# Real score products taken into the last encoder step, with mixing streams shifted against the second half's attention

## The chip, the cores and the metric

The kernel runs on one core of a Trainium2 chip. The metric is device time in microseconds (us), from the start of the program to its end. TensorE does the matmuls, VectorE (DVE) the sums and products that read PSUM or two tensors, ScalarE (ACT) conversions and table functions, GpSimd (POOL) products and sums in SBUF; SyncE (SP) and ACT issue the DMAs. Each engine runs its own instructions in order and waits on semaphores.

## The reference

A recommendation tower of 1024 rows: two encoders (real and imaginary), complex attention over N = 4 positions per head, an interaction, a normalised superposition, a measurement layer and three dense layers. What the change touches is the attention:

```
ar = einsum('bhnd,bhmd->bhnm', qr, kr) + einsum('bhnd,bhmd->bhnm', qi, ki)
ai = einsum('bhnd,bhmd->bhnm', qi, kr) - einsum('bhnd,bhmd->bhnm', qr, ki)
mag = sqrt(ar ** 2 + ai ** 2 + 1e-08) * HD ** (-0.5)
w = softmax(mag, axis=-1)
out_r = einsum('bhnm,bhmd->bhnd', w, vr)
out_i = einsum('bhnm,bhmd->bhnd', w, vi)
attn_r, attn_i = out_r @ Wo_r.T + bo_r, out_i @ Wo_i.T + bo_i
R = attn_r @ int_Wr.T - attn_i @ int_Wi.T
I = attn_r @ int_Wi.T + attn_i @ int_Wr.T
```

The kernel forms three products per pair of positions, real x real, imaginary x imaginary and (qr+qi) x (kr-ki), and gets ar and ai from them.

## The kernel before

All matmuls are fp32, done as three products of a high and a low part (w_hi, w_lo and a_hi, a_lo). The rows are worked in two halves of 512, each of BT = 4 tiles of 128. There are four encoder steps (half 0 real, half 0 imaginary, half 1 real, half 1 imaginary). A step is a first layer of four column blocks m, a normalisation, a second layer of four blocks n, and twelve blocks w, n that make q, k and v (w = 0, 1, 2). Weights come in "quads" of four chunks: raw holds one quad, SP loads chunk j of a quad once ACT has converted chunk j of the quad before (which waits until TensorE has used that slot), so SP runs about one quad ahead. Quads 0 to 11 of a step are the rest of the first layer, 12 to 27 the second layer (16 to 19 for n = 1, 24 to 27 for n = 3), 28 to 30 are q, k, v.

The attention of half 0 runs during steps 2 and 3, two tiles i0, i1 in each; that of half 1 runs during streams(0), the mixing of half 0. A tile's attention has four groups g of two heads. For each, SP loads q and k (`item_qk`), DVE forms products and reduces them (`scores`, L1641 and L1645); a softmax per tile, in which ACT takes a root and an exponential (`softmax`), gives weights in sm; then SP loads v into vv (`item_v`), POOL forms eight weighted sums (`value`: products into pv, two halving sums, the last into ao), and SP stores ao (`item_out`). vv and ao are single buffers, so the load of one group's v stands in SP's queue right behind the store of the group before, which waits for POOL. Everything that SP issues behind that store waits too, weights included.

streams(0) has four streams n, each with transposes of at_in, six products from four quads, and results that ACT and DVE put into rstage. Behind them dense(0) runs eight quads of a dense layer, whose low parts (w_lo from raw, L662) POOL makes; in POOL's queue they stand behind all value groups. In streams 1 to 3 POOL does three groups of the tile before and DVE (`own`) the fourth; the four groups of tile 3 are DVE's, behind the streams. ACT loads the attention of half 1 (`at_load(1, 0)`) ahead of the last dense quad, once all of it is stored. streams(1) then mixes half 1.

A stream on DVE is laid out by:

```
            def attention(n, values):
                def first():
                    scores(n + BT, 0, n * 2 + 0)
...
                def then():
                    for g in (2, 3):
                        scores(n + BT, g, n * 2 + 1)
                    if values:
                        own(n + (BT - 1), n - 1, G - 1, n + (BT + 1))
                    softmax(n + BT, n * 3 + BT * G, n + 1)
```

Of the kernel before, what the change touches and what calls it, by code (L numbers as in the profile page):

```python
# [30 lines left out]
F32 = mybir.dt.float32  # L31
# [7 lines left out]
P = 128  # L39
# [7 lines left out]
KD = D // P  # L47
# [26 lines left out]
EARLY_QUADS = 28  # L74

# [35 lines left out]
def build(nc, enc_w, xs, enc_rows, enc_cols, wo, int_w, post_w, top1, top2, mix_cols, post_row,  # L111
          ids, tables, y):
    ctx = ExitStack()
    with ctx:
# [76 lines left out]
        w_lo = place("w_lo", [P, RING, 512], F32R)  # L191
        gf = place("gf", [P, 2, HALF], F32)
        rows = place("rows", [P, HID], F32)
# [52 lines left out]
        qk2_loaded = sem("qk2_loaded")  # L246
        products = sem("products")
# [58 lines left out]
        def _(sp):  # L306
# [39 lines left out]
            def mix_qk(n, g):  # L346

                item_qk(2, n, g, n + BT, (qk, qk2)[g % 2], (qk_loaded, qk2_loaded)[g % 2], 2)
# [81 lines left out]
            for e in range(2):  # L430
# [14 lines left out]
                item_qk(0, i0, 0, i0)  # L445
                step_start(c0, 1, e, 3)
# [7 lines left out]
                for q, it, g in ((4, i0, 1), (5, i0, 2), (8, i0, 3), (9, i1, 0)):  # L454
                    quads_to(q)
                    item_qk(0, it, g, it)
                quads_to(13)
                item_v(0, i0, 0)
                item_qk(0, i1, 1, i1)
                quads_to(17)  # L460
                item_out(0, i0, 0, i0 * G + 0)
                item_v(0, i0, 1)
                quads_to(21)
                item_qk(0, i1, 2, i1)
                item_out(0, i0, 1, i0 * G + 1)
                item_v(0, i0, 2)
                quads_to(22)
                item_qk(0, i1, 3, i1)
                quads_to(25)
                item_out(0, i0, 2, i0 * G + 2)  # L470
                item_v(0, i0, 3)
                quads_to(29)
                item_out(0, i0, 3, i0 * G + 3)
                item_v(0, i1, 0)
                quads_to(30)
                for g in range(2):
                    item_out(0, i1, g, i1 * G + g)
                    item_v(0, i1, g + 1)
                quads_to(31)
                item_out(0, i1, 2, i1 * G + 2)  # L480
                item_v(0, i1, 3)
                item_out(0, i1, 3, i1 * G + 3)

# [41 lines left out]
            def own_v(k, bt, g, buffer=0, back=0):  # L525


                if back is not None:
                    sp.wait_ge(own_done, k + 1 - back)
                for c in range(2):  # L530
                    sp.dma_start(vv2[buffer][:, c, :, :], heads_of(qkv[2 + c, 2, :, bt], g))\
                        .then_inc(own_loaded[buffer], 16)

            def own_out(k, bt, g, buffer=0):
                sp.wait_ge(own_done, k + 2)
                for c in range(2):
                    sp.dma_start(heads_of(att[1, c, :, bt], g), ao2[buffer][:, c, :, :])\
                        .then_inc(own_stored[buffer], 16)
# [10 lines left out]
            def mix_stream(n, values, last=False):  # L549
                k = n * 3 + (BT * G - 3)  # L550
                mix_qk(n, 1)
                if values:
                    item_v(2, n - 1, 0)
                mix_quads(0, n, (0, 1) if values else (1,))
                mix_qk(n, 2)
                mix_quads(0, n, (2,), 0, 2)
                if values:
                    item_out(1, n - 1, 0, k)
                    item_v(2, n - 1, 1)
                    store_ri(0, n - 1)  # L560
                    own_v(n - 1, n - 1, 3)
                mix_quads(0, n, (2,), 2, 4)
                mix_quads(0, n, (3,), 0, 1)
                mix_qk(n, 3)
                mix_quads(0, n, (3,), 1, 3)
                if values:
                    item_out(1, n - 1, 1, k + 1)
                    item_v(2, n - 1, 2)
                mix_quads(0, n, (3,), 3, 4)
                if not last:  # L570
                    mix_qk(n + 1, 0)
                if values:
                    item_out(1, n - 1, 2, k + 2)
                    own_out(n - 1, n - 1, 3)
# [5 lines left out]
            item_qk(2, 0, 0, BT)  # L580
            mix_stream(0, False)
            with sp.Fori(1, N - 1) as n:
                mix_stream(n, True)
            mix_stream(N - 1, True, True)

            own = BT - 1
            own_v(own, BT - 1, 0, 1, None)
            own_v(own + 1, BT - 1, 1, 0, 1)
            for g in range(G):
                dense_quads(0, 2 * g, 2 * g + 2)  # L590
                if g == 0:
                    store_ri(0, N - 1)
                own_out(own + g, BT - 1, g, 1 - g % 2)
                if g + 2 < G:
                    own_v(own + g + 2, BT - 1, g + 2, 1 - g % 2, 1)
# [5 lines left out]
            for i, count in enumerate((own + G // 2, G // 2)):  # L601
                sp.wait_ge(own_stored[i], 32 * count + 32)
# [42 lines left out]
        def _(pool):  # L645
# [45 lines left out]
            def value(it, g, r, k=None):  # L691
# [19 lines left out]
            def values(it, g, k=None):  # L711
                for r in range(8):
                    value(it, g, r, k)
# [1434 lines left out]
```

## Time and profile before

| | us |
|---|---|
| median of 3 runs (lowest, highest) | 3246.93 (3245.07, 3248.66) |
| the profiled execution, device time | 3240.02 |
| its span in the trace | 3238.2 |
| TensorE busy | 2931.9 (91% of the span) |
| VectorE busy | 1409.2 (44%) |
| GpSimd busy | 1327.1 (41%) |
| ScalarE busy | 960.0 (30%) |

Busy shares are averages over stages with different limits; the rows further down are from single stages. Times in them are us from the start of the span. The mean granted clock of TensorE was 0.956 of full speed (full speed is 2.4 GHz).

### The profile page before, as it was taken

To read this page: it belongs to the slowest core of one execution; us is meant where nothing else is said; L and a number is where in the kernel's file an instruction comes from. 1 tells how busy PE (TensorE), PEld (TensorE's weight loads), DVE (VectorE), ACT (ScalarE), POOL (GpSimd) and SP (SyncE) were. 2 spreads that over 40 slices of the span, in tenths; PEclk is the share of its full clock that TensorE was granted. 3 is DMA by queue.
4 is the path that set the end of the run, shared out by engine and by line. 5 is a ranking of instruction groups with operands and counts; after the bars stand their busy time and mean duration, and the time that the engine had idled before them with its cause. 6 is when DMAs were issued, how large, how long until landed. Compare 5 with 4: busy or idle time off the path is not lost.

```text
span 3238.2 us, 37944 instructions
## 1 busy us (share of the span) xinstructions
PE 2931.9 (91%) x12768; PEld 2380.1 (73%) x12768; DVE 1409.2 (44%) x1602; ACT 960.0 (30%) x1550; POOL 1327.1 (41%) x1232
## 2 busy tenths in 40 slices
PE   9989999989999989999998999786856698989998
PEld 7878887878887768788777788665644577776676
DVE  0130121031021664412265622587879586755615
ACT  3253212244312224310325220221222334334224
POOL 7545426545525013444202546026655244444200
PEclk9999999999999999999999999998877899999999
DMA  8868757867756776765876765655654755554221
GB/s 268 246 188 249 228 177 246 247 201 235 238 176 225 233 222 176 234 183 184 269 218 177 233 200 175 217 178 162 210 169 149 249 185 179 190 155 142 75 84 46
DMA packets 450407, 632.98 MB, mean 195 GB/s; under 512 B 41537, under 2 KB 182849, under 8 KB 449730
## 3 DMA queue, kind: packets, MB, share of 16 engines
q1 hardware_dynamic: 340928, 433.69, 43.7%
q10 hardware_dynamic: 108290, 197.11, 18.7%
q8 instruction: 93, 1.52, 0.2%
q0 software_dynamic: 1024, 0.07, 0.1%
q14 instruction: 72, 0.59, 0.1%
HBM read 454.00 MB, written 176.72 MB: 195 GB/s over the span
## 4 chain that ended last, share of the span: by engine, by line
PE 59%; DVE 11%; DMA 9%; POOL 8%; issue 8%; SPq 3%; ACT 2%; ACTq 0%; POOLq 0%; DVEq 0%
PE ps L1294 19%; PE ps L1295 18%; PE ps L1296 18%; DVE prod L1641 4%; DVE dots L1645 3%; DMA raw<-enc_w 2%; DMA qk<-qkv_scratch 2%; POOL pv L703 2%; DMA w_lo<-late_lo_scratch 2%; POOL w_lo L662 1%; DMA vv<-qkv_scratch 1%; POOL pv L707 1%; POOL a_lo L662 1%; SPq L343 1%; PE ps L1319 1%
## 5 line engine op out<-in xcount | busy, mean ns | idle before, releaser
L881 ACT ACTIVATE w_hi<-raw 128x512 fp32r<-128x512 f32 x780 | 485.9, 630 | 1472.3 <-PE ps L1296 1036.1
L1294 PE MATMUL ps<-w_hi,a_hi 128*128 128x512 f32 x1568 | 623.7, 398 | 67.6 <-ACT w_hi L881 42.7
L1294 PE MATMUL ps<-a_hi,w_hi 128*128 128x512 f32 x1456 | 584.5, 401 | 65.8 <-DVE a_lo L1598 32.3
L1295 PE MATMUL ps<-w_lo,a_hi 128*128 128x512 f32 x1568 | 618.6, 395 | 0.0
L1296 PE MATMUL ps<-w_hi,a_lo 128*128 128x512 f32 x1568 | 617.9, 394 | 0.0
L703 POOL TENSOR_TENSOR pv<-sm,vv 128x512 f32<-128x512 f32 x200 | 257.2, 1286 | 779.5 <-DMA vv<-qkv_scratch 765.8
L1295 PE MATMUL ps<-a_lo,w_hi 128*128 128x512 f32 x1456 | 574.2, 394 | 0.0
L1296 PE MATMUL ps<-a_hi,w_lo 128*128 128x512 f32 x1456 | 574.0, 394 | 0.0
L662 POOL TENSOR_TENSOR w_lo<-raw,w_hi 128x512 fp32r<-128x512 f32 x312 | 406.5, 1304 | 396.9 <-ACT w_hi L881 396.1
L1294 PEld LDWEIGHTS ps<-w_hi,a_hi 128*128 128x128 f32 x1568 | 299.6, 191 | 145.0 <-issue 43.5
L1294 PEld LDWEIGHTS ps<-a_hi,w_hi 128*128 128x128 f32 x1456 | 278.2, 191 | 129.6 <-issue 43.3
L1296 PEld LDWEIGHTS ps<-w_hi,a_lo 128*128 128x128 f32 x1568 | 299.4, 191 | 63.5
L1295 PEld LDWEIGHTS ps<-w_lo,a_hi 128*128 128x128 f32 x1568 | 299.9, 191 | 61.7
L1296 PEld LDWEIGHTS ps<-a_hi,w_lo 128*128 128x128 f32 x1456 | 277.9, 191 | 60.0
L1295 PEld LDWEIGHTS ps<-a_lo,w_hi 128*128 128x128 f32 x1456 | 278.7, 191 | 57.1 <-issue 1.0
L1294 PE MATMUL ps<-w_hi,s_hi 128*128 128x512 f32 x768 | 298.8, 389 | 0.0
L1295 PE MATMUL ps<-w_lo,s_hi 128*128 128x512 f32 x768 | 298.8, 389 | 0.0
L1296 PE MATMUL ps<-w_hi,s_lo 128*128 128x512 f32 x768 | 298.7, 389 | 0.0
L1748 DVE TENSOR_TENSOR stage<-ps,rows 128x512 f32<-128x512 f32 x192 | 119.2, 683 | 396.7 <-PE ps L1296 396.7
L1641 DVE TENSOR_TENSOR prod<-qk 128x1536 f32<-128x1536 f32 x128 | 240.8, 1881 | 4.4
L1690 DVE TENSOR_TENSOR hid<-ps,rows 128x512 f32<-128x512 f32 x64 | 39.7, 682 | 431.9 <-PE ps L1296 431.9
L1645 DVE TENSOR_REDUCE dots<-prod 128x24 f32<-128x1536 f32 x128 | 224.4, 1753 | 4.4
(159 smaller groups left out, 3026.1 us busy)
## 6 DMA issues: line engine op xcount, KB each, us to landing
raw<-enc_w SPq DMA_DIRECT2D x560, 256.0 KB, 3.5
enc_lo_scratch<-w_lo SPq DMA_DIRECT2D x280, 256.0 KB, 3.6
w_lo<-enc_lo_scratch ACTq DMA_DIRECT2D x280, 256.0 KB, 3.0
qkv_scratch<-stage ACTq DMA_DIRECT2D x192, 256.0 KB, 2.4
w_lo<-late_lo_scratch ACTq DMA_DIRECT2D x184, 256.0 KB, 3.2
qk<-qkv_scratch SPq DMA_DIRECT2D x128, 256.0 KB, 5.5
raw<-xs SPq DMA_DIRECT2D x96, 256.0 KB, 3.8
late_lo_scratch<-pre_lo SPq DMA_DIRECT2D x72, 256.0 KB, 3.5
```

The source lines that it names most:

```text
L343: sp.dma_start(buffer[:, w, c, :, :], heads_of(qkv[t0 + c, w, :, bt], g))\
L662: pool.tensor_tensor(lo, raw[:, j, 0:width], hi.bitcast(F32), ALU.subtract)\
L703: pool.tensor_tensor(pv[:, :].rearrange("p (a d) -> p a d", d=HD), sm[:, 4, N * g + n, :, None].broadcast_to([P, 8, HD]), vv[:, c].rearran ...
L707: pool.tensor_tensor(pv2[:, :], pv[:, 0:2 * P], pv[:, 2 * P:4 * P], ALU.add).then_inc(pv_step, 1)
L881: act.activation(dst, raw[:, j, 0:width], ACT.Identity).then_inc(hi_done, 1)
L1294: pe.matmul(out, lh, rh, start=start, stop=False)
L1295: pe.matmul(out, lh, rl, start=False, stop=False)
L1296: return pe.matmul(out, ll, rh, start=False, stop=stop)
L1641: dve.tensor_tensor(prod[:, :].rearrange("p (x m d) -> p x m d", x=3, m=N), Q[:, :, n:n + 1, :].broadcast_to([P, 3, N, P]), K, ALU.mult)\
L1645: dve.tensor_reduce(dots[:, g, n, :, :].rearrange("p x m -> p (x m)"), prod[:, :].rearrange("p (a d) -> p a d", d=HD), AX_X, ALU.add)\
L1690: dve.tensor_tensor(hid[:, b, m * 512:(m + 1) * 512], bank(s, b), rows[:, m * 512:(m + 1) * 512], ALU.add).then_inc(bank_free[s], 1)
L1748: dve.tensor_tensor(stage[:, b, :], bank(s, b), rows[:, D * w:D * (w + 1)], ALU.add).then_inc(bank_free[s], 1)
```

## The change

Three things change, and with them the order of loads.

1. In step 3 q and k of half 1's real part are already stored. `r_scores` forms all real x real products there (16 items, a tile and a group each) into dots_r; `late_scores` later forms only the other two products, 1024 wide instead of 1536.
2. The attention of half 1 is shifted against the streams: groups 0 and 1 of tile 0 are done in step 3 behind the v blocks n = 0 and 1, and stream n does groups 2 and 3 of tile n and groups 0 and 1 of tile n + 1.
3. Weights of half 1 are kept per tile in wts. No `own` runs inside a stream any more; POOL does 3, 3, 3, 2 groups of the four tiles and DVE the other five (`OWN`) behind the streams. Loops over streams are written out.

```
+OWN = [(0, 3), (1, 3), (2, 3), (3, 3), (3, 2)]
+POOL_GROUPS = [3, 3, 3, 2]
+R_AHEAD = {2: range(0, 6), 3: range(6, 8)}
...
+            def r_qk(i):
+
+                if i < 3:
+                    sp.wait_ge(products, BT * (G * N) + N)
+                else:
+                    sp.wait_ge(r_products, 2 * (i - 3) + 2)
+                for w in range(2):
+                    sp.dma_start(qk[:, w, i % 3, :, :], heads_of(qkv[2, w, :, i // G], i % G))\
+                        .then_inc(r_loaded[i % 3], 16)
...
+                quads_to(17)
+                out_v(i0, 2, i0, 3)
+                quads_to(19)
+                out_v(i0, 3, i1, 0)
+                item_qk(0, i1, 2, i1)
...
+                out_v(i1, 0, i1, 1)
+                quads_to(28)
+                r_loads(3, 5)
...
+                out_v(i1, 1, i1, 2)
+                r_loads(5, 8)
                 quads_to(30)
...
+                out_v(i1, 2, i1, 3)
+                r_loads(8, 12)
                 quads_to(31)
...
+            def late_out(tile, g):
+                item_out(1, tile, g, BT * G + 3 * tile + g)
+
+            def mix_stream(n):
+                last = n == N - 1
+                mix_quads(0, n, (1,))
+                if n:
                     store_ri(0, n - 1)
...
+            for tile in range(BT):
+                for g in range(POOL_GROUPS[tile]):
+                    values(tile + BT, g, BT * G + 3 * tile + g, wts[:, tile])
...
-                    quads(0, 11)
+                    quads(0, 10)
                     softmax(tiles[0])
...
+                        elif last:
+                            for i in R_AHEAD[n]:
+                                r_scores(i)
...
+                        if last and w < 2:
+                            r_scores(2 * N + N * w + n)
+                        elif last and n < 2:
+                            late_scores(0, n)
...
                 def then():
...
+                    late_magnitude(n)
+                    if not last:
+                        late_scores(n + 1, 0)
+                    late_weights(n)
```

Where `out_v(it, g, nit, ng)` is `item_out` of one group and `item_v` of the next, and `r_loads` issues `r_qk` in step 3 alone.

**SP, last encoder step.** From the load of q and k for the last group of tile i1 (qk) to the first weights of the mixing (raw<-wo); att_scratch<-ao is the store of a group, vv the load of the next. Before:

```order
L343 DMA qk<-qkv_scratch 128x4x128 x4
L316 DMA raw<-enc_w 128x512 x12
L358 DMA att_scratch<-ao 128x4x128 x2
L352 DMA vv<-qkv_scratch 128x4x128 x2
L316 DMA raw<-enc_w 128x512 x16
L358 DMA att_scratch<-ao 128x4x128 x2
L352 DMA vv<-qkv_scratch 128x4x128 x2
L316 DMA raw<-enc_w 128x512 x4
L358 DMA att_scratch<-ao 128x4x128 x2
L352 DMA vv<-qkv_scratch 128x4x128 x2
```

And now, from the first loads for the real products on (the rows of qk at L370 are these loads):

```order
L370 DMA qk<-qkv_scratch 128x4x128 x6
L326 DMA raw<-enc_w 128x512 x12
L381 DMA att_scratch<-ao 128x4x128 x2
L375 DMA vv<-qkv_scratch 128x4x128 x2
L326 DMA raw<-enc_w 128x512 x4
L370 DMA qk<-qkv_scratch 128x4x128 x4
L326 DMA raw<-enc_w 128x512 x4
L381 DMA att_scratch<-ao 128x4x128 x2
L375 DMA vv<-qkv_scratch 128x4x128 x2
L370 DMA qk<-qkv_scratch 128x4x128 x6
L326 DMA raw<-enc_w 128x512 x4
L381 DMA att_scratch<-ao 128x4x128 x2
```

The loads for the real products stand in the queue behind stores that wait for POOL.

**DVE, last encoder step, second layer.** From the weights of tile i1 (sm) on; s_lo are the low parts of a block n, which free its banks. Before:

```order
L1674 TENSOR_TENSOR sm<-sm,mx 128x128
L1726 REGISTER_ALU
L1600 SCALAR_TENSOR_TENSOR s_lo<-ps,cols,s_hi 128x512
L1726 REGISTER_ALU
L1600 SCALAR_TENSOR_TENSOR s_lo<-ps,cols,s_hi 128x512
```

Now:

```order
L1777 TENSOR_TENSOR sm<-sm,mx 128x128
L1647 SCALAR_TENSOR_TENSOR s_lo<-ps,cols,s_hi 128x512 x4
L1704 TENSOR_TENSOR prod<-qk 128x1536
L1709 TENSOR_REDUCE dots_r<-prod 128x24
L1704 TENSOR_TENSOR prod<-qk 128x512
L1709 TENSOR_REDUCE dots_r<-prod 128x8
```

Before, the low parts of n = 2 were followed by those of n = 3. An item of r_scores is the last four rows; six items now stand between the two, two behind the low parts of n = 3, and one behind the sums (stage) of each of the eight q and k blocks.

**SP, a mixing stream.** Around the store of a group and the load of the next (ISA and REGISTER_ALU are waits and addresses). Before, in the loop over streams:

```order
L316 ISA
L316 DMA raw<-int_w 128x512
L314 REGISTER_ALU
L316 ISA
L316 DMA raw<-int_w 128x512
L356 ISA
L358 ISA
L358 DMA att_scratch<-ao 128x4x128
L358 ISA
L358 DMA att_scratch<-ao 128x4x128
L352 ISA
L352 DMA vv<-qkv_scratch 128x4x128
```

Now, the second of the four streams:

```order
L381 DMA att_scratch<-ao 128x4x128 x2
L375 DMA vv<-qkv_scratch 128x4x128 x2
L353 DMA qk_63<-qkv_scratch 128x4x128 x4
L326 DMA raw<-wo 128x512 x4
L552 DMA ri_scratch<-rstage 128x4x512
L554 DMA ri_scratch<-rstage 128x4x512
L326 DMA raw<-int_w 128x512 x4
L353 DMA qk<-qkv_scratch 128x4x128 x4
L381 DMA att_scratch<-ao 128x4x128 x2
L375 DMA vv<-qkv_scratch 128x4x128 x2
```

Before, half of the third quad (int_w) of a stream stood ahead of the store of a tile's group 0, and the second quad (wo) well ahead of it; now that store stands ahead of the second quad, and those of groups 1 and 2 ahead of the last quad and of the next stream's first.

## Rows read from the trace of the kernel before

**Rows 1.** Windows by stage: last encoder step, streams 0 and 1, dense(0).

```profile
core 0: us, PE busy (x) PEld busy (x) DVE busy (x) ACT busy (x) POOL busy (x), PEclk, DMA share, GB/s
1541.00:2060.00 519.00, 486.48 (x2149) 399.66 (x2147) 218.11 (x236) 134.66 (x211) 173.26 (x204) 0.98 0.67 207
2060.00:2144.00 84.00, 72.89 (x320) 59.80 (x320) 77.04 (x71) 24.00 (x40) 0.00 (x0) 0.95 0.66 204
2144.00:2259.00 115.00, 78.19 (x320) 63.54 (x320) 97.14 (x80) 25.84 (x44) 72.09 (x72) 0.84 0.57 176
...
2496.00:2581.00 85.00, 54.82 (x192) 41.27 (x192) 49.88 (x34) 24.37 (x37) 23.11 (x17) 0.82 0.83 269
```

**Rows 2.** Timeline of TensorE: start, us, what; idle before it and releaser.

```profile
2259.07 6.11 PE L1319 MATMUL ps<-ident,at_in 128*128 128x128 f32 x30 [19.89 <-DVE rstage L1808]
...
2496.34 0.76 PE L1294 MATMUL ps<-w_hi 128*128 128x512 f32 x1 [25.17 <-POOL w_lo L662]
...
2570.18 0.80 PE L1294 MATMUL ps<-w_hi 128*128 128x512 f32 x1 [16.11 <-DMA w_lo<-late_lo_scratch]
```

**Rows 3.** Groups of instructions on DVE, 2060 to 2496: count, busy us, mean ns.

```profile
L1641 DVE TENSOR_TENSOR prod<-qk 128x1536 f32<-128x1536 f32 x64 | 122.2, 1910 | 2.2
L1645 DVE TENSOR_REDUCE dots<-prod 128x24 f32<-128x1536 f32 x64 | 112.2, 1753 | 2.2
L1780 DVE TENSOR_REDUCE ao<-prod 128x256 f32<-128x1024 f32 x14 | 26.8, 1912 | 0.5
...
L1778 DVE TENSOR_TENSOR prod<-sm,vv 128x1024 f32<-128x1024 f32 x14 | 19.0, 1356 | 0.4
```

**Rows 4.** Timeline of POOL: first instructions of values, and the last of streams(0).

```profile
1917.21 1.04 POOL L703 TENSOR_TENSOR pv<-sm,vv 128x512 f32<-128x512 f32 x1 [23.93 <-DMA vv<-qkv_scratch]
...
1919.69 1.04 POOL L703 TENSOR_TENSOR pv<-sm,vv 128x512 f32<-128x512 f32 x1
...
2146.61 1.04 POOL L703 TENSOR_TENSOR pv<-sm,vv 128x512 f32<-128x512 f32 x1 [126.75 <-DMA vv<-qkv_scratch]
...
2159.58 2.44 POOL L703 TENSOR_TENSOR pv<-sm,vv 128x512 f32<-128x512 f32 x1
...
2163.45 2.44 POOL L703 TENSOR_TENSOR pv<-sm,vv 128x512 f32<-128x512 f32 x1
...
2479.74 0.45 POOL L709 TENSOR_TENSOR ao<-pv 128x128 f32<-128x128 f32 x1
```

**Rows 5.** Groups of instructions on POOL, 2040 to 2490: count, busy us, mean ns, idle before.

```profile
L703 POOL TENSOR_TENSOR pv<-sm,vv 128x512 f32<-128x512 f32 x72 | 112.1, 1557 | 229.3 <-DMA vv<-qkv_scratch 224.3
```

**Rows 6.** Timelines of SP and POOL between two groups in stream 1.

```profile
2212.43 0.99 SPq L358 DMA_DIRECT2D att_scratch<-ao  x2
...
2219.98 1.04 POOL L703 TENSOR_TENSOR pv<-sm,vv 128x512 f32<-128x512 f32 x1 [7.71 <-DMA vv<-qkv_scratch]
```

**Rows 7.** Timelines of the last encoder step (DVE, POOL, ACT, PE), and one landing from the chain.

```profile
1703.56 0.29 DVE L1674 TENSOR_TENSOR sm<-sm,mx 128x128 f32<-128x128 f32 x1
...
1784.78 1.04 POOL L703 TENSOR_TENSOR pv<-sm,vv 128x512 f32<-128x512 f32 x1 [46.51 <-DMA vv<-qkv_scratch]
...
1808.37 1.04 POOL L703 TENSOR_TENSOR pv<-sm,vv 128x512 f32<-128x512 f32 x1
...
1809.34 0.63 ACT L881 ACTIVATE w_hi<-raw 128x512 fp32r<-128x512 f32 x1 [2.09 <-PE ps L1296]
...
1845.00 7.17 DMA raw<-enc_w
...
1852.95 0.49 PE L1294 MATMUL ps<-a_hi,w_hi 128*128 128x512 f32 x1 [3.23 <-ACT w_hi L881]
```

**Rows 8.** Timelines of the last encoder step, later (ACT, DVE).

```profile
1864.54 0.63 ACT L881 ACTIVATE w_hi<-raw 128x512 fp32r<-128x512 f32 x1 [2.08 <-PE ps L1296]
...
1929.56 2.48 DVE L1748 TENSOR_TENSOR stage<-ps,rows 128x512 f32<-128x512 f32 x4 [6.63 <-PE ps L1296]
1940.43 2.48 DVE L1748 TENSOR_TENSOR stage<-ps,rows 128x512 f32<-128x512 f32 x4 [8.39 <-PE ps L1296]
```

More of the change, by code:

```diff
@@ L246, in build @@
         qk2_loaded = sem("qk2_loaded")
+        r_loaded = [sem(f"r_loaded{c}") for c in range(3)]
+        r_products, r_scored = sem("r_products"), sem("r_scored")
         products = sem("products")
@@ L445, in _ @@
                 item_qk(0, i0, 0, i0)
+                item_v(0, i0, 0)
                 step_start(c0, 1, e, 3)
@@ L578, in _ @@
+            mix_quads(0, 0, (0,))
+            LAST_UNITS = 16 * (STEPS - 1) * 3 * N
+            sp.wait_ge(stored[0], LAST_UNITS + 16 * 2 * N + 16)
+            sp.wait_ge(r_products, 2 * BT * G)
+            for g in range(3):
+                mix_qk(0, g)
             for b in range(BT):
                 sp.wait_ge(stored[b], 16 * STEPS * 3 * N + 16)
[L580 to L595, printed above, removed]
+            item_v(2, 0, 0)
+            mix_qk(0, 3)
@@ L598, in _ @@
+            for n in range(N):
+                mix_stream(n)
+            own_out(0)
+            own_v(2)
+            dense_quads(0, 1, 2)
+            store_ri(0, N - 1)
+            own_out(1)
+            own_v(3)
+            dense_quads(0, 2, 4)
+            late_out(BT - 1, 1)
+            dense_quads(0, 4, 5)
+            own_out(2)
+            own_v(4)
+            dense_quads(0, 5, 6)
+            own_out(3)
+            dense_quads(0, 6, 8)
+            own_out(4)
             for c in range(2):
@@ L599, in _ @@
                 sp.wait_ge(ri_stored[c], 16 * N + 16)
-            for i, count in enumerate((own + G // 2, G // 2)):
-                sp.wait_ge(own_stored[i], 32 * count + 32)
+            for i in range(2):
+                sp.wait_ge(own_stored[i], 32 * ((len(OWN) + 1 - i) // 2) + 32)
             unit_load(0, 0, 0, 0)
@@ L1111, in _ @@
                           strength[:, BT:2 * BT, :, :].rearrange("p t i j -> p t (i j)")).then_inc(strength_stored, 16)
-            at_load(0, 0)
-            with act.Fori(0, N - 1) as n:
-                stream(0, n, n + BT)
-            stream(0, N - 1, N + BT - 1, last=True)
+            for n in range(N):
+                stream(0, n, n + BT, last=n == N - 1)
             dense_highs(0, 0, 7)
@@ L1122, in _ @@
                     .then_inc(strength_loaded, 16)
-            act.wait_ge(ao_stored, (BT * G + 3 * (BT - 1)) * 32 + 32)
-            for i, count in enumerate((BT - 1 + G // 2, G // 2)):
-                act.wait_ge(own_stored[i], 32 * count + 32)
+            act.wait_ge(ao_stored, (BT * G + sum(POOL_GROUPS)) * 32 + 32)
+            for i in range(2):
+                act.wait_ge(own_stored[i], 32 * ((len(OWN) + 1 - i) // 2) + 32)
             at_load(1, 0)
```

272 lines of the change are left out of this document (156 added, 116 removed).

## The prediction

> **What bounds the kernel now.** I read the windows by stage first. In the last encoder step [rows 1] TensorE (PE) is busy 486 of 519 us at a clock of 0.98: matmuls bound it, and DVE (218 us) and POOL (173 us) are idle more than half the time. The mixing of half 0 is another matter [rows 1]: stream 0 takes 84 us and stream 1 115 us, and they hold only 73 and 78 us of PE. DVE is busy for 97 of the 115 us, POOL for 72. Dense(0) takes 85 us for 55 us of PE. The rest are waits, and TensorE's timeline says for what [rows 2]: a stream's transposes wait 19.9 us for DVE's rstage, the dense layer's first matmul waits 25.2 us for a low part from POOL, and its last quad 16.1 us for late_lo, which ACT issues only behind the load of half 1's finished attention. DVE's share comes from the groups on its engine [rows 3]: 64 products of 1.91 us and 64 reductions of 1.75 us, and the four pairs of an own group, 1.36 + 1.91 us each.
>
> The third thing to see is POOL. A value (three instructions) follows the one before after 2.48 us when DVE is quiet (1917.21 to 1919.69) and after 3.87 us during DVE's products (2159.58 to 2163.45) [rows 4]. Its nine groups of streams(0) run from 2146.6 to 2480.2 [rows 4], one after another, and between two of them lies the chain store, load, landing. POOL's idle time of 229.3 us ahead of first products [rows 5], less the 126.8 us ahead of the first of all [rows 4], leaves some 12.5 us a chain and 26 us a group. Where SP stood waiting at the store the chain took 7.7 us [rows 6].
>
> **The change, part by part.** *Work on DVE in the streams.* A 1024-wide pair has no row of its own kind. The bounds are two thirds of the 1536 pair (2.44 us) and an own pair (3.27 us) [rows 3]; the second reduces over strides, so I take 2.45 us, and 2.73 us against POOL. With two sums at a third of a 1536-wide product, 0.64 us each, a group falls from about 16 to 12.2 us, and 13.1 us of own leave each stream: DVE's 97 us become some 69. The 19.9 us wait goes, since only one group and the softmax stand ahead of rstage. PE's 78 us would bound a stream then, if POOL and SP kept up.
>
> *They don't.* POOL gets eleven groups instead of nine. They start earlier: the weights of tile 0 need only two score groups in stream 0 and come behind ACT's conversions of the last quad, that is behind 7 us of transposes and four of the six products at 11 us (72.9 us of PE in that stream [rows 1]), with 4 us of softmax: 55 us after 2060, 2115 instead of 2146.6. Eleven groups are 88 values. I count eleven score groups of 12.3 us behind that start, 78% of them beside a working POOL: 105 us. Beside the short pairs I take 4.1 us per value, two in three pairs of 2.73, because a product of 1.2 us and a gap of 1.2 us hold no whole value of 2.2 us: 25.6 values. The own groups cover 36 us at a value per pair of 3.3 us: 11 values. The other 51.4 cost 2.48 us, 127 us. That is 268 us, 24.4 us a group, and ten chains of 7.7 us: POOL ends at 2115 + 268 + 77 = 2460, against 2480.2. Each stream holds three groups and three chains, 96 us, more than PE's 78: as each store now stands ahead of a quad in SP's queue, TensorE will wait for the second quad of a stream, some 20 us. The bounds: groups of 20 us with chains of 7 end at 2405, groups of 26 us with chains of 12 at 2521.
>
> *Dense and the end.* Before, dense ran 57.8 us from its first matmul (2496.3) to the wait before its last quad (2570.2 less 16.1) [rows 2]. Its first quad is loaded early now, so TensorE starts 2 us behind POOL: 2460 + 2 + 58 = 2520. The last own group waits for a load that stands behind quad 4, some 38 us into dense, and takes 7 us of landing and 13.1 of DVE: it ends at about 2520 too, so the store, ACT's load and the 16 us ahead of the last quad stay: 2538, and 8 us of matmuls and 3 us of DVE follow: streams(1) starts at 2550 instead of 2581 [rows 1]. **30 us gained**, with bounds of 85 gained and 30 lost.
>
> *Real products in step 3.* 16 items of four instructions, about 5 us each by the two widths [rows 3] (a 512-wide pair by a third: 1.2 us), 80 us on an idle DVE. That alone is hidden: a block of q or k takes 10.87 us (1929.56 to 1940.43) and its sums 2.5 [rows 8]. Their loads are the point. Item 5 stands ahead of the low parts of n = 3, which free the banks for the second q block, and its load stands behind the store of group 1 of tile i1. Those groups cannot start before the tile's weights, which come about 5 us after ACT's conversions of quad 23 (1864.5) [rows 8]: 1870. Group 0 takes 26 us beside items 0 to 2, the chain 8, group 1 takes 24, store, load and landing 9: item 5 starts at 1937, the banks are free at 1945. TensorE wants them at 1929.5, when the first q block ends [rows 8]. Item 8 stands ahead of the sums of the second block, and its load behind group 2: 1928 + 8 + 27 + 9 = 1972, plus item and sums 1980. TensorE wants those banks for the fourth block at 1951, 10.87 us behind the second block's end (1940.43) [rows 8]. That is 29 us, in which the first delay is contained; I take **27 us lost**, a little towards the lower bound. With groups at 20 us it is 11, with all at their slowest 32.
>
> Beside this stands a rule of the Trainium skill, page "GPSIMD Engine Reference", section "8. Key points": GpSimd shares its SBUF interfaces with VectorE and contends with VectorE instructions that read two SBUF inputs. The real products are such instructions, so moving them beside the groups of half 0 would slow those; the step from 2.48 to 3.87 us [rows 4] agrees. Without it those three groups would take 20 us each and this term would be 11 us; with it, 27.
>
> *Order of loads in steps 2 and 3.* The weights of tile i0 come a quad, 10.9 us, earlier: 1693 instead of 1703.6 [rows 7]. Groups 0 to 3 then follow, bounded by their places in SP's queue; group 3 starts at about 1787 and lies beside the same products as the group that started at 1784.8 and began its last value at 1808.4 [rows 7]: it ends near 1812. Its store and eight more issues stand ahead of quad 19, which leaves at 1817.5 and needs the 7.2 us landing and 0.6 us of ACT: 1825.3. TensorE wants it at 1817.5 (ACT's first conversion for that quad was at 1809.3, three chunks of 2.72 us earlier) [rows 7]. 7.5 us lost in each step. The wait of 3.2 us at 1852.95 [rows 7], and its like in step 2, goes; two early loads of v cost about 1 us a step at its start. **11 us lost**, bounds 4 and 18.
>
> The sum: 27 + 11 - 30 = +8 us on the profiled execution's 3240.0, so 3248. That execution lies 6.9 us below the median of the runs: 3255.
>
> **The rivals.** *Forecast: POOL's groups cost what the contended rows say.* Own range 3242 to 3268. What speaks for it: the nine groups of before took about 26 us each [rows 4, 5], beside longer products. Chance 0.40.
>
> *POOL is quicker (the other side).* All three terms hang on the time of a group. If it falls to 21.5 us, since DVE's shorter products leave POOL more room, the streams give 32 us more, step 3 loses 9 us less and quad 19 some 6 us less: 3208. Break-even lies at about half a microsecond below my 24.4. For it: 2.48 us per value is there whenever DVE is quiet, and DVE has less to do. Against it: a product of 1.2 us and a gap of 1.2 us no longer hold a whole value of 2.2 us. Chance 0.27.
>
> *The real products' loads come in time.* If SP reaches them before the banks are wanted, step 3 loses nothing there: 3228. Against it: even groups of 20 us bring item 5 too late. Chance 0.10.
>
> *The chain between groups stays long.* Before, it was some 12.5 us on average [rows 5]. At 10 us and more, each 1 us costs ten: 3278 and above. For it: at streams 1 to 3 the queue holds as many loads as before. Against it: SP now stands at the store. Chance 0.23.
>
> **How the numbers follow.** About 0.2%, 6.5 us, is what a measurement of this kernel can tell. The forecast's own range reaches from -5 to +21: of its 0.40, some 0.02 lies below -6.5, 0.18 within, 0.20 above. The quicker POOL (0.27) and the loads in time (0.10) are faster but for 0.04; the long chain (0.23) is slower. Faster 0.35, same 0.22, slower 0.43. The range takes in the nearer parts of both outer cases: 3212 to 3285.
>
> **What would show it.** PE idle in step 3 at the second and fourth q block, some 15 us and 10 us, released by DVE, with DVE waiting for loads of qk; PE idle near 8 us in quad 19 of steps 2 and 3, released by ACT; stream 0 near 75 us and streams 1 to 3 near 95, their waits at the second quad released by ACT's conversions; the last value of streams(0) 345 us after its first; none of the 19.9 us waits for rstage. A mean group time away from 24 us, or chains away from 8, would make the prediction wrong; so would a stream that waits for DVE still.

## The result, and the profile after

| | median, us (lowest, highest) | ratio to the kernel before, 95% interval |
|---|---|---|
| before | 3246.93 (3244.08, 3248.66) | |
| after | 3261.16 (3258.40, 3269.32) | 1.0048 (1.0034 to 1.0063) |

The change makes the kernel slower by 14 us, 0.48%. The forecast was 3255 us, and slower was given 0.43. The profiled execution took 3258.40 us, its span 3256.6 us, which is 18.4 us more than that of before.

The windows by stage of the kernel after, cut at the starts of the stages (columns as in [rows 1]; the first is the last encoder step, then streams 0 to 2 and dense(0)):

```profile
core 0: us, PE busy (x) PEld busy (x) DVE busy (x) ACT busy (x) POOL busy (x), PEclk, DMA share, GB/s
1558.50:2116.40 557.90, 496.36 (x2140) 405.97 (x2140) 324.45 (x320) 132.50 (x207) 192.16 (x203) 0.94 0.68 210
2116.40:2195.90 79.50, 73.05 (x319) 60.67 (x320) 56.49 (x68) 23.65 (x40) 14.64 (x16) 0.93 0.69 219
2195.90:2275.50 79.60, 71.74 (x322) 58.54 (x321) 67.59 (x73) 25.51 (x44) 51.69 (x57) 0.98 0.75 233
2275.50:2368.00 92.50, 72.93 (x321) 59.65 (x320) 67.93 (x72) 25.96 (x44) 65.54 (x74) 0.91 0.74 233
...
2512.00:2597.00 85.00, 54.56 (x192) 41.09 (x192) 29.75 (x20) 24.40 (x37) 22.89 (x18) 0.81 0.87 273
```

Beside [rows 1] two things stand out. The last encoder step now takes 558 us where it took 519, with only 10 us more of busy TensorE (PE). Stream 1 takes 80 us where it took 115, with DVE busy for 68 us where it was 97. PE's timeline says what it waits for (encoder steps 2 and 3, then streams 2 and 3, then the dense layer):

```profile
1316.96 0.79 PE L1341 MATMUL ps<-a_hi,w_hi 128*128 128x512 f32 x1 [12.47 <-ACT w_hi L930]
...
1848.70 0.79 PE L1341 MATMUL ps<-a_hi,w_hi 128*128 128x512 f32 x1 [12.26 <-ACT w_hi L930]
...
1973.74 0.79 PE L1341 MATMUL ps<-w_hi,s_hi 128*128 128x512 f32 x1 [12.66 <-DVE s_lo L1647]
...
2005.20 0.80 PE L1341 MATMUL ps<-w_hi,s_hi 128*128 128x512 f32 x1 [6.65 <-DVE stage L1861]
...
2311.17 0.79 PE L1341 MATMUL ps<-a_hi,w_hi 128*128 128x512 f32 x1 [13.80 <-ACT w_hi L930]
...
2404.19 0.79 PE L1341 MATMUL ps<-a_hi,w_hi 128*128 128x512 f32 x1 [15.53 <-ACT w_hi L930]
...
2513.49 0.77 PE L1341 MATMUL ps<-w_hi 128*128 128x512 f32 x1 [52.05 <-POOL w_lo L711]
...
2586.87 0.80 PE L1341 MATMUL ps<-w_hi 128*128 128x512 f32 x1 [15.35 <-DMA w_lo<-late_lo_scratch]
```

The first two rows are quad 19 of steps 2 and 3. The next two are the second and the fourth q block of step 3. None of the four is in the kernel before. The waits of 19.9 and 17.8 us at a stream's transposes are gone; in their place PE waits 14 to 16 us at the second quad of streams 2 and 3, and 52 us ahead of the dense layer where it waited 25 [rows 2].

Where the 18.4 us of the two profiled executions come from is read by setting the same matmul of both side by side along the program. The second is 2.0 us late at the start of step 2 already, ahead of all that is changed. It falls back 13.5 us more in step 2, 15.6 us in step 3 up to quad 22, and 25.2 us from there to the transposes of stream 0 (2117.0 against 2060.6). Between these and the transposes of streams(1) it wins back 39.8 us (480.7 us against 520.5), and 1.9 us are lost behind it. The parts that belong to the change sum to 29.1 + 25.2 - 39.8 = 14.5 us; the 2.0 and the 1.9 us lie outside of it.

**Quad 19.** POOL, SP and ACT of step 3, from their timelines (the first products of groups 0, 1 and 3 of tile i0, the last sum of group 3, its store, the weights behind that store, and their first conversion):

```profile
1712.52 1.17 POOL L752 TENSOR_TENSOR pv<-sm,vv 128x512 f32<-128x512 f32 x1 [118.02 <-DVE sm L1777]
...
1750.68 1.04 POOL L752 TENSOR_TENSOR pv<-sm,vv 128x512 f32<-128x512 f32 x1 [12.34 <-DMA vv<-qkv_scratch]
...
1812.04 1.05 POOL L752 TENSOR_TENSOR pv<-sm,vv 128x512 f32<-128x512 f32 x1 [8.76 <-DMA vv<-qkv_scratch]
...
1835.61 0.46 POOL L758 TENSOR_TENSOR ao<-pv 128x128 f32<-128x128 f32 x1
...
1836.10 0.93 SPq L381 DMA_DIRECT2D att_scratch<-ao  x2
...
1841.84 8.35 SPq L326 DMA_DIRECT2D raw<-enc_w  x7
...
1847.94 0.63 ACT L930 ACTIVATE w_hi<-raw 128x512 fp32r<-128x512 f32 x1 [21.33 <-DMA raw<-enc_w]
```

SP issues the store 0.03 us behind POOL's last sum: it has stood there. Quad 19 leaves 5.7 us later and PE starts at 1848.7. It does not start at full speed, as the windows of PE around that wait show (busy time, then PEclk):

```profile
1826.00:1836.00 10.00, 10.00 (x46) 1.00 0.19 54
...
1848.70:1852.20 3.50, 3.50 (x8) 0.50 0.87 263
...
1856.00:1866.00 10.00, 10.00 (x46) 1.00 0.48 130
```

After 12 idle us the granted clock is 0.50 (1.2 GHz), and back at 1.00 less than 6 us on. Set beside the same matmuls of the kernel before, PE is 19.4 us late ahead of the wait and 34.5 us late once it is back at full speed: 15.1 us, of which 12.3 are the wait. So the wait costs 2.9 us more than its length, and the one in step 2 costs 2.5 us more (4.7 us late ahead of it, 19.7 behind).

**The real products.** DVE's timeline at items 3, 5 and 8:

```profile
1939.54 1.95 DVE L1704 TENSOR_TENSOR prod<-qk 128x1536 f32<-128x1536 f32 x1 [12.86 <-DMA qk<-qkv_scratch]
...
1965.78 1.77 DVE L1704 TENSOR_TENSOR prod<-qk 128x1536 f32<-128x1536 f32 x1 [15.20 <-DMA qk<-qkv_scratch]
...
1997.50 1.76 DVE L1704 TENSOR_TENSOR prod<-qk 128x1536 f32<-128x1536 f32 x1 [10.19 <-DMA qk<-qkv_scratch]
```

All three wait for loads of q and k, each of which left SP behind a store that waited for POOL.

**POOL in the streams.** Groups of instructions, from the first value to the end (count, busy us, mean ns, idle before them; to be read against [rows 5]):

```profile
L752 POOL TENSOR_TENSOR pv<-wts,vv 128x512 f32<-128x512 f32 x88 | 96.7, 1099 | 239.6 <-DVE wts L1784 159.3 <-DMA vv<-qkv_scratch 74.3
L756 POOL TENSOR_TENSOR pv<-pv 128x256 f32<-128x256 f32 x88 | 87.1, 990 | 6.9
L758 POOL TENSOR_TENSOR ao<-pv 128x128 f32<-128x128 f32 x88 | 54.2, 616 | 6.9
```

Busy time and small gaps are 238.0 + 6.0 + 6.9 + 6.9 us, 23.4 us a group; the waits for vv are 74.3 us, 7.4 a chain. POOL runs from 2180.1 to 2512.1, 332 us for eleven groups, where nine took 334 [rows 4].

### The profile page after: what moved, and what is told of

Read it like the earlier page. It is cut to its first block, busy times and chain, and to the rows that moved or that the text cites. A ratio compares the mean times of both kernels' runs of the same rounds, so it can differ in the third digit from the quotient of the medians.

```text
span 3256.6 us, 37011 instructions
## 1 busy us (share of the span) xinstructions
PE 2930.6 (90%) x12768; PEld 2375.9 (73%) x12768; DVE 1405.3 (43%) x1650; ACT 959.3 (29%) x1550; POOL 1365.1 (42%) x1280
## 3 DMA queue, kind: packets, MB, share of 16 engines
q10 hardware_dynamic: 108290, 197.11, 18.4%
q0 software_dynamic: 1024, 0.07, 0.1%
## 4 chain that ended last, share of the span: by engine, by line
PE 51%; POOL 19%; DMA 11%; issue 9%; DVE 5%; SPq 3%; ACT 2%; POOLq 0%; ACTq 0%; DVEq 0%
PE ps L1341 16%; PE ps L1342 16%; PE ps L1343 16%; POOL pv L752 7%; POOL pv L756 5%; DMA vv<-qkv_scratch 4%; POOL ao L758 3%; DMA raw<-enc_w 2%; DMA w_lo<-late_lo_scratch 2%; DMA qk<-qkv_scratch 1%; SPq L353 1%; POOL w_lo L711 1%; POOL strength L785 1%; POOL a_lo L711 1%; PE ps L1538 1%
## 5 line engine op out<-in xcount | busy, mean ns | idle before, releaser
L1341 PE MATMUL ps<-w_hi,a_hi 128*128 128x512 f32 x1568 | 618.3, 394 | 38.5 <-DMA w_lo<-enc_lo_scratch 13.5
L752 POOL TENSOR_TENSOR pv<-sm,vv 128x512 f32<-128x512 f32 x128 | 147.0, 1148 | 476.6 <-DVE sm L1777 362.6
L1341 PE MATMUL ps<-w_hi,s_hi 128*128 128x512 f32 x768 | 301.1, 392 | 20.2 <-DVE s_lo L1647 12.7
L756 POOL TENSOR_TENSOR pv<-pv 128x256 f32<-128x256 f32 x216 | 197.9, 916 | 16.9
L752 POOL TENSOR_TENSOR pv<-wts,vv 128x512 f32<-128x512 f32 x88 | 96.7, 1099 | 239.6 <-DVE wts L1784 159.3
```

The costliest lines, as they stand in the source:

```text
L752: pool.tensor_tensor(pv[:, :].rearrange("p (a d) -> p a d", d=HD), weights[:, N * g + n, :, None].broadcast_to([P, 8, HD]), vv[:, c].rearr ...
L756: pool.tensor_tensor(pv2[:, :], pv[:, 0:2 * P], pv[:, 2 * P:4 * P], ALU.add).then_inc(pv_step, 1)
L1341: pe.matmul(out, lh, rh, start=start, stop=False)
```

## The experiments

Each group of runs was timed beside the kernel before on the same chip; its median there lay between 3237 and 3247 us, so the ratios are what is compared; for e1 to e4 they lie some 0.001 below the quotient of the two medians beside them. The last two columns are PE's timeline: the start of stream 0's transposes, and the time from there to those of streams(1).

| | median, us | before beside it | ratio, 95% interval | stream 0 at | streams(0) and dense |
|---|---|---|---|---|---|
| before | | | | 2060.6 | 520.5 |
| after | 3261.16 | 3246.93 | 1.0048 (1.0034 to 1.0063) | 2117.0 | 480.7 |
| e1 store at 21 | 3225.67 | 3237.06 | 0.9954 (0.9935 to 0.9972) | 2083.5 | 479.6 |
| e2 loads first | 3229.12 | 3237.06 | 0.9964 (0.9947 to 0.9980) | 2089.6 | 480.9 |
| e3 both | 3203.97 | 3237.06 | 0.9885 (0.9859 to 0.9910) | 2061.6 | 480.1 |
| e4 in streams | 3260.12 | 3237.06 | 1.0060 (1.0040 to 1.0079) | 2089.7 | 504.4 |
| e5 in streams, store at 21 | 3233.40 | 3241.91 | 0.9974 (0.9960 to 0.9989) | 2071.9 | 504.9 |
| e6 two buffers | 3163.16 | 3241.91 | 0.9761 (0.9740 to 0.9782) | 2059.4 | 444.7 |
| e7 one input | 3201.62 (one run) | 3241.91 | | 2059.0 | 484.8 |
| e8 lows first | 3152.29 | 3239.28 | 0.9738 (0.9714 to 0.9761) | 2060.8 | 429.3 |

**e1, the store at quad 21.**

```diff
                 quads_to(19)
-                out_v(i0, 3, i1, 0)
                 item_qk(0, i1, 2, i1)
                 quads_to(21)
                 item_qk(0, i1, 3, i1)
+                out_v(i0, 3, i1, 0)
```

> The changed kernel, with the store of the last group of tile i0 (and the load of tile i1's first v) moved in SP's queue from ahead of quad 19 to ahead of quad 21 and behind the loads of q and k; nothing else. Theory A: the waits of 12.5 us ahead of quad 19 in steps 2 and 3 are SP standing at a store that POOL has not reached, with quad 19's weights behind it; both go and nothing takes their place: 3261 - 25 = 3236 us (3231 to 3242). Theory B: the quad is late because more loads stand in the queue there, not because of POOL; the q and k loads still stand there, and the time stays at 3255 us or more. The two waits for real products (12.7 and 6.7 us) stay by both.

Both waits at quad 19 are gone, though loads of q and k still stand ahead of that quad, and nothing longer than 2 us takes their place. The waits for real products stay (PE's timeline):

```profile
1941.06 0.79 PE L1341 MATMUL ps<-w_hi,s_hi 128*128 128x512 f32 x1 [12.97 <-DVE s_lo L1647]
...
1972.39 0.79 PE L1341 MATMUL ps<-w_hi,s_hi 128*128 128x512 f32 x1 [6.51 <-DVE stage L1861]
```

Against the kernel after the ratio falls by 0.0094, some 30 us. In the trace the two waits are worth 27 of the 33 us by which stream 0 starts earlier; 6 us lie ahead of the edit, between two executions. Theory A holds.

**e2, the loads ahead of the stores.**

```diff
                 quads_to(27)
+                r_loads(3, 6)
                 out_v(i1, 0, i1, 1)
                 quads_to(28)
-                r_loads(3, 5)
+                r_loads(6, 8)
                 quads_to(29)
+                r_loads(8, 9)
                 out_v(i1, 1, i1, 2)
-                r_loads(5, 8)
+                r_loads(9, 12)
                 quads_to(30)
+                r_loads(12, 13)
                 out_v(i1, 2, i1, 3)
-                r_loads(8, 12)
+                r_loads(13, 16)
                 quads_to(31)
                 item_out(0, i1, 3, i1 * G + 3)
-                r_loads(12, 16)
```

> The changed kernel, with the loads of the real products moved ahead of the stores that wait for POOL: items 3 to 5 ahead of the store of tile i1's group 0, 6 to 8 ahead of that of group 1, 12 ahead of that of group 2. DVE's order is the same. Theory A: the waits at the second and fourth q block come from these loads alone; both go, 12.7 + 8 to 10 us: 3240 us (3235 to 3246). Theory B: six items of 5 us and more on DVE between two sets of low parts are themselves too long; then at most 5 us come back: 3256 us or more. The waits at quad 19 stay by both.

The mirror image: the waits at the q blocks are gone, with the same sixteen items at the same places on DVE, and those at quad 19 stay:

```profile
1315.58 0.79 PE L1343 MATMUL ps<-a_hi,w_hi 128*128 128x512 f32 x1 [12.52 <-ACT w_hi L932]
...
1845.53 0.79 PE L1343 MATMUL ps<-a_hi,w_hi 128*128 128x512 f32 x1 [11.93 <-ACT w_hi L932]
```

Stream 0 starts 27.3 us earlier than in the kernel after, 25 of them behind these places. It is the loads, not DVE's time (theory A).

**e3, both moves.**

> Both moves together. If each of the two causes stands alone, the gains add: 3261 - 25 - 21 = 3215 us (3209 to 3224), below the kernel before. If a second wait takes the place of one of them, or POOL's groups of tile i1 come too late for a step that is now shorter and at_in is late at the start of the mixing, at least 10 us of it are missing: 3225 us or more.

The gains add, within the intervals: the ratio is 0.0163 under that of the kernel after, some 53 us, where the two moves alone gave 0.0094 and 0.0084, and stream 0 starts at 2061.6, as in the kernel before. From there on nothing has changed: 480.1 us, and the wait ahead of the dense layer is still there.

```profile
2457.49 0.77 PE L1343 MATMUL ps<-w_hi 128*128 128x512 f32 x1 [50.30 <-POOL w_lo L713]
```

With the queue in order the change makes the kernel 1.15% faster than before.

**e4, the real products back in the streams**, with the rest of the change as it is.

```diff
-                        elif last:
-                            for i in R_AHEAD[n]:
-                                r_scores(i)
...
-                        if last and w < 2:
-                            r_scores(2 * N + N * w + n)
-                        elif last and n < 2:
+                        if last and w == 2 and n < 2:
                             late_scores(0, n)
...
-                    at = prod[:, 0:2 * N * P]
-                    dve.tensor_tensor(at.rearrange("p (x m d) -> p x m d", x=2, m=N),
-                                      Q[:, 1:3, n:n + 1, :].broadcast_to([P, 2, N, P]), K[:, 1:3], ALU.mult)\
+                    at = prod[:, 0:3 * N * P]
+                    dve.tensor_tensor(at.rearrange("p (x m d) -> p x m d", x=3, m=N),
+                                      Q[:, 0:3, n:n + 1, :].broadcast_to([P, 3, N, P]), K[:, 0:3], ALU.mult)\
```

> The changed kernel without its first part: no real products in step 3, all three products (1536 wide) in the shifted scores of the streams; the shift, the weights per tile and the order of the stores stay. Theory A (the streams are set by POOL, which the products slow): step 3 gets back some 22 us and its last four groups on POOL take 19.8 us again instead of 24.5; in the streams 11 groups become longer, from 23.4 to some 25 us each, so POOL ends some 18 us later: 3257 us (3250 to 3266). Theory B (the gain of the streams came from less work on DVE): the streams lose their whole gain of 40 us: 3275 us or more. Theory C (only the shift counts, widths do not): 3240 us or less.

Stream 0 starts 27 us earlier than in the kernel after: 25 us are the waits at the q blocks, 8.6 us lie ahead of them, where the edit changes nothing, and 6.4 us are lost again to a longer wait for at_in (see e5). The streams lose 23.7 us. POOL's groups say why; the first row is the last four groups of step 3, the second the eleven of the streams:

```profile
L749 POOL TENSOR_TENSOR pv<-sm,vv 128x512 f32<-128x512 f32 x32 | 33.4, 1044 | 89.1 <-DVE sm L1773 64.4 <-DMA vv<-qkv_scratch 22.5
...
L749 POOL TENSOR_TENSOR pv<-wts,vv 128x512 f32<-128x512 f32 x88 | 124.3, 1412 | 238.9 <-DVE wts L1780 161.2 <-DMA vv<-qkv_scratch 71.7
```

A product of POOL falls from 1250 to 1044 ns in step 3 and rises from 1099 to 1412 ns in the streams. There a group takes 25.5 us on average, as expected, and POOL needs 352 us from its first value to its last where it needed 332; that is 20 of the 23.7 us. The time lies at the slow end of what theory A gave (on the scale of the first comparison 3266). B and C are out: 16 of the 40 us of the streams are there without the narrower products, 24 need them. The 16 us belong to the shift, the new split of groups between POOL and DVE and the order of the stores together; no run takes these apart.

**e5, the same with the store at quad 21**, the edits of e4 and e1 together.

> The run without real products in step 3 (all three products in the streams), and with the store of group 3 at quad 21: what the first part of the change is worth once neither of its two costs in the queue is there, by comparison with the run with both moves. Theory A (POOL sets the streams, wider products hold it longer): 22 us more in the streams, as measured without the move, and some 7 us more at their start: 3204 + 29 = 3233 us (3225 to 3240), that is no faster than the kernel before. Theory C (widths do not count once the queue is in order): within 6 us of 3204.

As expected: 3233 us, and 3229 on the scale of e3's comparison. Beside e3 this prices the first part of the change once its loads do no harm: 0.9974 against 0.9885, some 29 us (25 by the medians). In the trace (an execution 6 us above its median) 25 us lie in the streams and 10 at their start, most of these a longer wait for at_in (18.7 against 10.8 us in e3). The timelines of DVE and ACT show what delays that load, first in e3, then here:

```profile
2049.99 2.48 DVE L1863 TENSOR_TENSOR stage<-ps,rows 128x512 f32<-128x512 f32 x4
2053.08 2.01 ACTq L1086 DMA_DIRECT2D at_in<-att_scratch  x2
...
2060.62 2.47 DVE L1854 TENSOR_TENSOR stage<-ps,rows 128x512 f32<-128x512 f32 x4
2064.15 1.72 ACTq L1081 DMA_DIRECT2D at_in<-att_scratch  x2
```

ACT issues it behind the stores of the third v block, and these need DVE's sums (stage). DVE does one group of scores ahead of the sums of the second v block and one ahead of those of the third. With all three products the second of them takes 15.5 us from its first instruction to the sums, with two 11.3. So some 8 us of the price lie on DVE; the 25 us of the streams lie mainly on POOL, which needs 355 us from its first value to its last where it needed 331.

**e6, two buffers for v and the sums**, on top of e3.

```diff
+        vvb = place("vvb", [P, 2, N, P], F32, s0 + 52 * KB)
+        aob = place("aob", [P, 2, N, P], F32, s0 + 56 * KB)
...
-                item_out(1, tile, g, BT * G + 3 * tile + g)
+                j = 3 * tile + g
+                sp.wait_ge(pv_step, (BT * G + j) * 24 + 27)
+                buffer, stored_ = ((ao, ao_stored), (aob, aob_stored))[j % 2]
+                for c in range(2):
+                    sp.dma_start(heads_of(att[1, c, :, tile], g), buffer[:, c, :, :]).then_inc(stored_, 16)
+                if j + 2 < sum(POOL_GROUPS):
+                    late_v((j + 2) // 3, (j + 2) % 3)
```

> Both moves, and a second pair of buffers for v and for the sums of POOL in the mixing of half 0: each load of v is issued two groups ahead, so that POOL no longer waits for store, load and landing between groups; its work and DVE's are the same. Theory A (POOL's groups and the chains between them, one after another, set the streams and the start of the dense layer): ten chains of 7.3 us go from POOL, it ends some 65 us earlier, the waits of 13 to 16 us at a stream's second quad and the 50 us ahead of the dense layer go, and the dense layer then ends behind DVE's own groups and their loads: 3204 - 35 = 3169 us (3150 to 3185). Theory B (the streams are set by the matmuls and DVE, the wait ahead of the dense layer is covered by the own groups at its end anyway): 3195 us or more.

41 us less than e3, near the 35 expected. POOL goes from group to group in 0.2 us within a tile. The waits of 13 and 16 us at the second quad of streams 2 and 3 are down to 1.5 and 0.3 us, and the wait ahead of the dense layer falls from 50 to 35 us although PE gets there 21 us sooner, counted from stream 0 (POOL, then PE):

```profile
2148.18 1.04 POOL L793 TENSOR_TENSOR pv<-wts,vvb 128x512 f32<-128x512 f32 x1 [0.17 <-POOL ao L799]
...
2205.72 1.04 POOL L793 TENSOR_TENSOR pv<-wts,vvb 128x512 f32<-128x512 f32 x1 [7.11 <-DVE wts L1823]
...
2245.37 0.49 PE L1380 MATMUL ps<-a_hi,w_hi 128*128 128x512 f32 x1 [1.48 <-ACT w_hi L968]
...
2419.08 0.76 PE L1380 MATMUL ps<-w_hi 128*128 128x512 f32 x1 [34.77 <-POOL w_lo L726]
```

So POOL with its chains, not PE or DVE, set the length of the streams in e3 (theory A). The number came by another way than expected, though, and is in part luck. POOL was to end some 65 us earlier and ends 36 us earlier, counted from stream 0: at each new tile it now waits 7 to 9 us for DVE's weights (wts, the second row), and its groups take 24.5 us instead of 23.5. The wait ahead of the dense layer was to go, and 35 us of it stay.

**e7, products of one input** in step 3, on top of e3. The scores are then without their real products.

```diff
-                    dve.tensor_tensor(at.rearrange("p (n m d) -> p n m d", n=rows_, m=N),
-                                      Q[:, first:last, None, :].broadcast_to([P, rows_, N, P]),
-                                      K[:, None, :, :].broadcast_to([P, rows_, N, P]), ALU.mult)\
+                    dve.tensor_scalar(at.rearrange("p (n a) -> p n a", n=rows_),
+                                      K.rearrange("p m d -> p (m d)")[:, None, :].broadcast_to([P, rows_, N * P]),
+                                      0.5, None, ALU.mult)\
```

> Both moves, and the products of the real parts in step 3 replaced by a product of K with a constant, of the same width and place, which reads one tensor in SBUF instead of two (the scores are then without their real products, so the output is another one). Theory A (POOL is held while DVE runs an instruction that reads two tensors in SBUF): the last four groups of step 3 on POOL take 19.7 us again instead of 21.4 to 24.7. Theory B (POOL is slowed by any DVE instruction that is as fast as a product of one input can be, or by DVE being busy at all): they stay at 21 us or more. The time itself hardly changes (3204, within 8 us), as those groups end in time in both.

POOL's products of the last four groups of step 3, first in e3:

```profile
L754 POOL TENSOR_TENSOR pv<-sm,vv 128x512 f32<-128x512 f32 x32 | 38.9, 1215 | 76.7 <-DVE sm L1779 47.7 <-DMA vv<-qkv_scratch 26.8
```

and in e7, with one of DVE's new instructions:

```profile
L754 POOL TENSOR_TENSOR pv<-sm,vv 128x512 f32<-128x512 f32 x32 | 33.7, 1053 | 78.8 <-DVE sm L1779 47.4 <-DMA vv<-qkv_scratch 29.2
...
1877.73 1.74 DVE L1706 TENSOR_SCALAR prod<-qk 128x1536 f32<-128x1536 f32 x1
```

The wide instruction takes DVE 1.74 us, as long as the shortest of the products (1.75 us in the kernel after), at the same place in the program, and POOL is all but undisturbed: its groups take 19.8 to 20.2 us, against 21.4 to 24.7 in e3. It is the second input, not DVE being busy (theory A).

**e8, low parts first**, on top of e6: the eight values of POOL's last group between the low parts of the first dense quads.

```diff
                     for r in range(8):
-                        late_value(tile, g, r)
+                        if (tile, g) != (BT - 1, POOL_GROUPS[BT - 1] - 1):
+                            late_value(tile, g, r)
...
             for q in range(8):
                 dense_lows(dense, q)
+                if q < 4:
+                    for r in (2 * q, 2 * q + 1):
+                        late_value(BT - 1, POOL_GROUPS[BT - 1] - 1, r)
```

> The kernel with two buffers, and POOL's eight values of its last group put between the low parts of the first four dense quads instead of ahead of all of them. Theory A (the 34.8 us that TensorE waits ahead of the dense layer are POOL's last group of 25.6 us, ahead of the first low part in its queue): that wait falls to some 10 us, the loads of v for DVE's last groups come earlier with the dense quads, and streams(1) starts earlier by nearly as much: 3163 - 20 = 3143 us (3136 to 3153). Theory B (DVE's own groups and the load of the finished attention fix the last dense quad): the wait moves to the last quad, 3157 us or more.

The first wait falls from 34.8 to 9.0 us, but part of it comes back within the layer, where each quad now stands behind two values, and the last quad's 16 us stay:

```profile
2391.78 0.77 PE L1384 MATMUL ps<-w_hi 128*128 128x512 f32 x1 [9.00 <-POOL w_lo L726]
...
2441.23 0.76 PE L1384 MATMUL ps<-w_hi 128*128 128x512 f32 x1 [7.95 <-POOL w_lo L726]
...
2479.05 0.80 PE L1384 MATMUL ps<-w_hi 128*128 128x512 f32 x1 [15.97 <-DMA w_lo<-late_lo_scratch]
```

Streams(0) and dense are 15.4 us shorter than in e6, the median 11 us, less than the 20 expected. The median, 3152 us, lies at the slow end of theory A's span; by the ratios the gain is 7.5 us, and on e6's scale 3157 us lies at theory B's bound. So the time does not decide. The trace does in part: the first wait falls as theory A says, and against theory B the last quad's wait does not grow (15.7 us in e6). The two ratios' intervals overlap a little, so that it beats e6 rests on the trace; both beat the kernel before, by 2.4 and 2.6%.

## Why the prediction was right, and which term was off

Sign and size held (+8 us forecast, +14 measured), but as a sum of two errors that partly cancel: the order of loads cost 18 us more than forecast, and the streams gave 10 us more. That the sum came out near is in part luck.

**Order of loads in steps 2 and 3: forecast 11 us lost (4 to 18), measured 29.** This is the term that was mis-sized. The mechanism was right: quad 19 waits behind the store of group 3, and e1 takes it away. The step that failed is the 7.5 us. The first group began when the prediction says (1712.5 is 1693 on the clock of before, step 3 being 19.4 us late by then), but group 3 ended 5 us later than the 1812 written down (1836.1 less 19.4 is 1816.7): the chain between the first two groups took 12.3 us, not 8. With the matmul wanted at the same time as before, 7.5 became 12.3 us, and 12.5 in step 2. The forecast had no term for the low clock behind such a wait, 2.9 and 2.5 us, so quad 19 cost 15 us a step in place of 7.5. The start of a step, with the early loads of v, cost 3.9 and 2.8 us ahead of quad 19, not 1; no run takes these loads away, so that this is their price is not shown. The wait that went gave back 3.4 and 3.9 us, near the 3.2 forecast. The upper bound, 18, was too low as well. (By the order of SP six issues, not eight, follow the store's own two ahead of quad 19; the 5.5 us taken for them is near the 5.7 measured.)

**Real products in step 3: forecast 27, measured 25.2.** The waits are at the two blocks named, released by DVE, which waits for loads that SP holds behind POOL. The times held: set back by the 31.1 us that step 3 was late by then, item 5 starts at 1934.7 where 1937 was written down, item 8 at 1966.4 where it was 1972. By forecast the first wait was to be some 15 us and the second 10; they were 12.7 and 6.7; the rest of the 25 us is the low clock behind each and shorter waits. e2 shows that the loads are all of it. The rival in which they come in time is e2's kernel, which had to be written.

**Streams and dense: forecast 30 gained, measured 39.8.** POOL's end is what set it, as forecast. POOL started 63 us into the streams where 55 was forecast and 86 was the value before. It needed 332 us, where 345 was forecast: groups of 23.4 instead of 24.4 us, chains of 7.4 instead of 7.7. PE's first dense matmul followed 1.4 us behind POOL's last value, where 16 us lay before, and 84 us later streams(1) began, as before (85). Against the kernel before these differences are 22.9 + 1.6 + 14.7 + 0.6 us. Against the forecast the late start lost 8 us, the shorter run of POOL gave 13, and the way from POOL's end to streams(1), 86 us where 90 was forecast, gave some 4 more. The waits at the second quad are there in streams 2 and 3, 14 and 16 us where some 20 were forecast. Stream 1, forecast at 95 us, took 80: the store that stands ahead of its second quad left SP at 2203.9, 8 us into the stream, and PE waited 3.5 us there. Stream 0 took 79 us where 75 was forecast.

**The rivals.** A quicker POOL (21.5 us groups) did not come, nor chains of 10 us. The nearest was the first: POOL's groups in the streams came out 1 us quicker than forecast, which is past the break-even that the prediction names, about half a microsecond; yet the kernel is slower. With the order of loads at its 11 us the sum would have been 25.2 + 11 - 39.8 = -4 us. The 18 us by which that one term was too small decide the sign.

## What to carry to other kernels

A store that waits for a slow engine holds all that stands behind it in its queue, whatever that is for: price every load behind it by the time at which that engine ends, and take the lateness of each link of the chain ahead of it into the bound. Work put on an idle engine is free only if its loads come in time; here the work was hidden and the loads cost 25 us, and putting the loads ahead of the stores gave them back. When a stream's length is set by one engine's groups with transfers between them, a second buffer was worth more (35 us in the streams) than the narrower products (24 us).

## What the runs showed of the hardware

POOL is not slowed evenly beside DVE: it is held. POOL's and DVE's timelines of the kernel after, over the same 4 us:

```profile
1909.31 0.74 POOL L756 TENSOR_TENSOR pv<-pv 128x256 f32<-128x256 f32 x1
1910.12 0.47 POOL L758 TENSOR_TENSOR ao<-pv 128x128 f32<-128x128 f32 x1
1910.66 2.44 POOL L752 TENSOR_TENSOR pv<-sm,vv 128x512 f32<-128x512 f32 x1
1913.18 0.74 POOL L756 TENSOR_TENSOR pv<-pv 128x256 f32<-128x256 f32 x1
...
1910.28 1.92 DVE L1704 TENSOR_TENSOR prod<-qk 128x1536 f32<-128x1536 f32 x1
1912.23 1.75 DVE L1709 TENSOR_REDUCE dots_r<-prod 128x24 f32<-128x1536 f32 x1
```

POOL's sum that was under way when DVE's product began takes its 0.47 us, as ever. The product that POOL issues 0.38 us into DVE's takes 2.44 us instead of 1.04, and ends 0.9 us behind DVE's, so it was held for about the rest of that. The next sum lies beside DVE's reduction, which reads one tensor, and takes its quiet 0.74 us. DVE is held in turn. Its product took 1.92 us here and 1.75 us at its shortest; one that begins 0.19 us into a product of POOL takes 2.47 us:

```profile
2004.88 1.04 POOL L752 TENSOR_TENSOR pv<-sm,vv 128x512 f32<-128x512 f32 x1
...
2005.07 2.47 DVE L1704 TENSOR_TENSOR prod<-qk 128x1536 f32<-128x1536 f32 x1
```

In the streams the 1024-wide products took 1.54 us on average, and 1.69 us in e6, where POOL hardly pauses, against 1.22 us at their shortest.

The hold of POOL agrees with the Trainium skill, page "GPSIMD Engine Reference", section "8. Key points", by which GpSimd contends with VectorE instructions that have two SBUF inputs; e7, which takes away the second input alone, bears it out.
